# Post-norm attention with an FP4 feed-forward network: two projections swapped, a bias moved, and split scores in the stage of the weights

### Which function is being tuned?

```python
qkv = tokens @ qkv_w.T + qkv_b                # 16 heads of 16 features
q, k = rotate(q), rotate(k)                   # rotary positions
q, k = q / norm(q), k / norm(k)
attn = softmax(q @ k.T * 16 ** -0.5)
x = layernorm(x + (attn @ v) @ out_w.T + out_b)
# feed-forward, each operand quantised to FP4 in blocks of 16 and dequantised
gate, y = fp4(x) @ fp4(w_gate).T, fp4(x) @ fp4(w_up).T     # 704 features
h = silu(gate) * y
x = layernorm(x + fp4(h) @ fp4(w_down).T)
```

### Which lines change?

- In units 0 to 7 VectorE adds V's bias right behind normalising, and no longer behind the rotation.
- From unit 15 on TensorE runs the query/key projection ahead of the attention projection.
- In units 8 to 14 TensorE's list is a new one: each score block is issued in two halves, with the sum over values (`output`) of the block two back between them; the other matmuls follow at blocks 0, 4, 5 and 6.
- The high part of the transposed weights is copied by VectorE and no longer by ScalarE.

```diff
@@ block.tensor
-            def score(a, j):
+            def score(a, j, parts=(0, 1)):
...
-                for p in range(2):
+                for p in parts:
...
                 for m in range(KB // 2):
+                    if a is not None and u < C2:
+                        for j in (2 * m, 2 * m + 1):
+                            score(a, j, (0,))
+                            if j >= 2:
+                                output(a, j - 2)
+                            elif ap is not None:
+                                output(ap, KB - 2 + j)
+                            score(a, j, (1,))
+                            if j == 0:
+                                if u - 1 != W_LAST:
+                                    weight_transposes(earlier[1])
+                            if j == 4:
+                                qk_projection(ta, t3)
+                                weight_transposes(weights[0])
+                            if j == 5:
+                                attention_projection(t1)
+                            if j == 6:
+                                v_projection(ta)
+                                x_transposes(tq)
+                        if m == KB // 2 - 1 and u == W_LAST:
+                            weight_transposes(weights[1])
+                        continue
...
                     if m == 2:
                         down(t3, 0)
+                        qk_projection(ta, t3)
                         attention_projection(t1)
-                        qk_projection(ta, t3)
                         weight_transposes(weights[0])
@@ block.scalar
-            def weight_high(w):
...
-                if u - 1 != W_LAST:
-                    weight_high(earlier[1])
                 exps(a, 3)
...
                 exps(a, 6)
-                weight_high(weights[0])
                 exps(a, 7)
                 xq_high(tq)
                 square(ta)
-                if u == W_LAST:
-                    weight_high(weights[1])
@@ block.vector
-            def weight_low(w):
+            def weight_parts(w):
...
                 if w < DC:
                     columns = slice(w * P, (w + 1) * P)
+                    hi, lo = wdn_hi[:, :, columns], wdn_lo[:, :, columns]
+                    wait(dve, "pe_wd", "a", w)
+                    dve.tensor_copy(hi[:, 0:4, :], first_half(BB)).then_inc(S["vec_wd"], 1)
+                    wait(dve, "pe_wd", "b", w)
+                    dve.tensor_copy(hi[:, 4:IC, :], second_half(BC)).then_inc(S["vec_wd"], 1)
...
                 else:
                     columns = slice((w - DC) * P, (w - DC + 1) * P)
-                    wait(dve, "act_wg", "hi", w - DC)
+                    wait(dve, "pe_wg", "t", w - DC)
+                    dve.tensor_copy(wgu_hi[:, :, columns], two_chunks(BC)).then_inc(S["vec_wg"], 1)
+                    wait(dve, "vec_wg", "hi", w - DC)
                     dve.tensor_tensor(wgu_lo[:, :, columns], two_chunks(BC), wgu_hi[:, :, columns], ALU.subtract)\
                        .then_inc(S["vec_wg"], 1)
...
                 if u < ATTN:
                     normalise(before)
+                    add_v_bias(tb)
                     rotate_sine(tb)
                     split_x(ta)
...
                         rotate(dve, tb)
-                    add_v_bias(tb)
                     add_qk_bias(ta)
```

More of the change, by code:

```diff
@@ L155, in attention_and_fp4_ffn @@
             "act_xqT": ["hi"], "act_gate": ["t0", "t1"], "act_hT": ["a", "b"],
-            "act_wg": ["hi"], "act_wd": ["a", "b"],
             "vec_xs": ["lo"], "vec_qk": ["qk"], "vec_v": ["v"], "rot_s": ["rot_s"], "ssq": ["ssq"],
@@ L164, in attention_and_fp4_ffn @@
             "vec_c4": ["y", "stats", "aggr", "out"],
-            "vec_w": QUANT, "vec_wg": ["lo"], "vec_wd": ["a", "b"],
+            "vec_w": QUANT, "vec_wg": ["hi", "lo"], "vec_wd": ["hi_a", "hi_b", "a", "b"],
             "rot_c": ["rot_c"], "rot": ["rot"], "lo": ["lo_k", "lo_q"],
@@ L648, in _ @@
                 tq, t2, t3 = item(u, CQ), item(u, C2), item(u, C3)
-                weights, earlier = weights_of(u), weights_of(u - 1)
+                weights = weights_of(u)
                 if u < ATTN:
@@ L910, in weight_low @@
                     columns = slice(w * P, (w + 1) * P)
[L911 to L916, removed]
+                    hi, lo = wdn_hi[:, :, columns], wdn_lo[:, :, columns]
[3 more added lines that the diff above has]
+                    dve.tensor_copy(hi[:, 4:IC, :], second_half(BC)).then_inc(S["vec_wd"], 1)
+                    wait(dve, "vec_wd", "hi_a", w)
+                    dve.tensor_tensor(lo[:, 0:4, :], first_half(BB), hi[:, 0:4, :], ALU.subtract)\
+                       .then_inc(S["vec_wd"], 1)
+                    wait(dve, "vec_wd", "hi_b", w)
+                    dve.tensor_tensor(lo[:, 4:IC, :], second_half(BC), hi[:, 4:IC, :], ALU.subtract)\
+                       .then_inc(S["vec_wd"], 1)
                 else:
                     columns = slice((w - DC) * P, (w - DC + 1) * P)
-                    wait(dve, "act_wg", "hi", w - DC)
+                    wait(dve, "pe_wg", "t", w - DC)
+                    dve.tensor_copy(wgu_hi[:, :, columns], two_chunks(BC)).then_inc(S["vec_wg"], 1)
+                    wait(dve, "vec_wg", "hi", w - DC)
                     dve.tensor_tensor(wgu_lo[:, :, columns], two_chunks(BC), wgu_hi[:, :, columns], ALU.subtract)\
@@ L968, in _ @@
                 if u - 1 != W_LAST:
-                    weight_low(earlier[1])
+                    weight_parts(earlier[1])
                 weight_quantize(weights[0], *range(5, 8))
@@ L992, in _ @@
                 quantize_h(t2, 7)
-                weight_low(weights[0])
+                weight_parts(weights[0])
                 xqT_parts(tq)
                 if u == W_LAST:
-                    weight_low(weights[1])
+                    weight_parts(weights[1])
         @block.gpsimd
```

### Where does the old version spend its time?

The page is one execution under the profiler, slowest core; times in us unless marked ns, Lnnn a source line. Parts: engine busy times, 40 slices in busy tenths (PEclk is TensorE's granted clock), DMA queues, the critical chain, the costliest instruction groups (busy, mean ns, idle before and its releaser), DMA issues.

```text
span 1642.6 us, 30116 instructions
## 1 busy us (share of the span) xinstructions
PE 1509.6 (92%) x10402; PEld 810.8 (49%) x10402; DVE 1199.4 (73%) x2778; ACT 1322.7 (81%) x1758; POOL 884.9 (54%) x679
## 2 busy tenths in 40 slices
PE   3477789999999999999999999999999999999765
PEld 2322224555555555555555555555555555555665
DVE  4565467777777777777777777877778777666886
ACT  1178879988899888998889998898988899999321
POOL 5645546666566665666656666666665664111210
PEclk9989989999999999999999999999999999999887
DMA  3312232222222222222222222222222221111100
GB/s 99 67 43 59 62 69 63 56 65 69 66 72 56 63 69 65 73 60 59 69 66 72 55 63 69 66 72 61 58 69 66 72 58 54 40 40 39 52 23 13
DMA packets 235239, 99.22 MB, mean 60 GB/s; under 512 B 158544, under 2 KB 226256, under 8 KB 235088
## 3 DMA queue, kind: packets, MB, share of 16 engines
q1 hardware_dynamic: 234656, 96.45, 22.8%
q10 hardware_dynamic: 432, 0.85, 0.2%
HBM read 38.01 MB, written 25.69 MB: 39 GB/s over the span
## 4 chain that ended last, share of the span: by engine, by line
PE 81%; DVE 6%; ACT 6%; issue 4%; DMA 1%; SPq 1%; POOL 0%; DVEq 0%; POOLq 0%; ACTq 0%
PE bank L395 34%; PE pv L387 25%; PE scores L372 15%; ACT prob L558 4%; PE bank L401 4%; PE bank L462 3%; DMA osum<-inverse_sums 1%; ACT qk L584 1%; DVE qk L229 1%; DVE h_v L706 1%; DVE h_am L697 1%; DVE h_v L711 0%; DMA prob<-in_qkv_wT 0%; DVE h_v L709 0%; ACT h_e L606 0%
## 5 line engine op out<-in xcount | busy, mean ns | idle before, releaser
L558 ACT ACTIVATE prob<-scores 128x1024 f32<-128x1024 f32 x1024 | 994.7, 1029 | 91.9 <-PE scores L372 90.5
L387 PE MATMUL pv<-prob,vbuf 128*32 128x512 f32 x4096 | 500.1, 606 | 0.0
L1012 POOL TENSOR_TENSOR rnorm<-ssqc,mhalf 128x32 f32<-128x32 f32 x64 | 363.8, 5684 | 5.4
L372 PE MATMUL scores<-qT,kT 64*128 64x512 f16 x2048 | 328.9, 385 | 38.1 <-ACT prob L558 36.4
L1026 POOL TENSOR_TENSOR ve<-mv,epsb 128x1 f32<-128x1 f32 x128 | 68.4, 534 | 439.1 <-DVE mv L810 374.9
L372 PEld LDWEIGHTS scores<-qT,kT 64*128 64x128 f16 x2048 | 80.3, 93 | 346.7 <-ACT prob L558 258.0
L387 PEld LDWEIGHTS pv<-prob,vbuf 128*32 128x32 f32 x4096 | 107.8, 110 | 260.1 <-issue 259.9
L229 POOL TENSOR_TENSOR qk<-rot_c,qk 128x512 f16<-128x512 f32 x112 | 131.6, 1197 | 178.1 <-ACT qk L584 178.1
L395 PE MATMUL bank<-wgu_hi,xqT_hi 128*128 128x352 f32 x512 | 193.1, 377 | 18.4 <-DVE xqT_lo L832 18.4
L395 PE MATMUL bank<-wgu_hi,xqT_lo 128*128 128x352 f32 x512 | 168.8, 330 | 0.0
L395 PE MATMUL bank<-wgu_lo,xqT_hi 128*128 128x352 f32 x512 | 168.0, 328 | 0.0
(11 more groups left out here) (84 smaller groups left out, 2673.9 us busy)
## 6 DMA issues: line engine op xcount, KB each, us to landing
attn_outT<-osb SPq DMA_DIRECT2D x64, 256.0 KB, 2.0
xT_s<-in_xT SPq DMA_DIRECT2D x64, 128.0 KB, 2.2
oraw<-attn_outT SPq DMA_DIRECT2D x128, 64.0 KB
osum<-inverse_sums SPq DMA_DIRECT2D x128, 64.0 KB
xb<-in_x SPq DMA_DIRECT2D x64, 128.0 KB, 2.5
out<-y SPq DMA_DIRECT2D x64, 128.0 KB, 1.9
h<-in_gate_up_w SPq DMA_DIRECT2D x11, 128.0 KB, 2.1
kT<-qk SPq DMA_TRANSPOSE x64, 3.2
```

The source lines that it names most:

```text
L372: last = pe.matmul(scores[:, p, ab, :], kT[rows, k_pair + p, j * P:(j + 1) * P], qT[rows, q_pair + p, :], start=True, stop=True, tile_posi ...
L387: last = pe.matmul(pv[r:r + 2 * HD, :], values, prob[:, (a * KB + j) % 3, hh, :], start=j == 0, stop=j == KB - 1, tile_position=(0, r))
L558: act.activation(prob[:, (a * KB + j) % 3, 2 * p:2 * p + 2, :], scores[:, p, :, :], ACT.Exp, scale=SM_SCALE).then_inc(S["act_exp"], 1)
L1012: pool.tensor_tensor(rnorm[:, t % 2, :], ssqc[:], mhalf[:].broadcast_to([P, 2 * H]), ALU.pow)\
```

### What were the times without the change?

| | before |
|---|---|
| median of 3 runs | 1645.15 us (1644.76 to 1645.36) |
| the profiled execution | 1644.34 us, span 1642.6 us |
| TensorE (PE) busy | 1509.6 us, 92% |
| ScalarE (ACT) busy | 1322.7 us, 81% |
| VectorE (DVE) busy | 1199.4 us, 73% |
| GpSimd (POOL) busy | 884.9 us, 54% |
| mean granted clock of TensorE | 0.98 of full speed |

### What did the forecast say?

It took a closed loop to bound the first eight units, ScalarE units 8 to 14, and gapless TensorE units 16 to 63. The terms -14 - 7 + 43 = +22 us gave 1667 us, range 1638 to 1681.

### What happened to the run time?

The edit cost 0.87% of the run time.

| | before | after |
|---|---|---|
| median | 1645.04 us | 1659.62 us (1657.52 to 1660.92, 4 runs) |
| ratio | | 1.0087, 95% interval 1.0075 to 1.0099 |
| span of the profiled execution | 1642.6 us | 1655.7 us |

A forecast was written before the change was run, and what follows sets the result against it.

The forecast's parts named there:

- The swap costs about 0.9 us in each of 48 units: Units 16 to 63: TensorE idles from about 714.2 to 715.1 awaiting VectorE's read; some 0.9 us a unit, 43 us.
- V's bias right behind normalising shortens the first units: First eight units: the 10.15 us loop shortens by about 2 us a unit, 14 us over seven units.
- the loop that was to remain: First eight units: with V's bias moved, VectorE's own list and the projection close the loop; about 2 us less a unit.
- Units 8 to 14, where the weights are prepared: ScalarE sets the pace, loses two 0.41 us copies, partly lost in waiting; about 1 us a unit, 7 us in all.
- The sum of +22 us: Whole kernel: -14 - 7 + 43 = +22 us, predicted 1667 us; slower by over 0.2% had chance 0.78.
- The way to the other side: Read earlier in most units, idle about 0.3 us (14 us), gains hold: about 1635 us; faster by over 0.2%: 0.16.

### Why was the prediction right or wrong?

The main cause, outright: with the two projections swapped, TensorE stands idle about 0.9 us in each of the units 16 to 63, waiting until VectorE has read the second part of h's transposes out of the bank that the query/key projection writes. Before, the attention projection, 1.03 us and in another bank, ran in just that time. The swap alone, made in the kernel before, took it from 1644.4 to 1685.6 us, +41.2 us; the change without the swap took 1617.8 us; and with the order on TensorE as changed but VectorE's read put ahead of three of its steps the time was 1618.1 us. With 0.7 us of other matmuls moved into the gap it was 1623.2 us. The wait alone makes the loss.

- *The swap costs about 0.9 us in each of 48 units, 43 us.* Right: 41.2 us, and the mean of the units from 20 to 60 went from 22.76 to 23.64 us. That VectorE's read hangs on VectorE's earlier work, and so comes no sooner when TensorE needs it sooner, was right as well: ScalarE's high part was done at 727.26 us, and the read still ended only at 728.73.
- *V's bias right behind normalising shortens the first units by about 2 us each, 14 us in all.* The mechanism was right and the size too small: a unit went from 10.15 to 7.03 us, 3.12 us less and not 2, and by unit 7 the kernel was 20.3 us ahead. The mis-sized term is the loop that was to remain, VectorE's own list and the projection: the 2 us were an estimate, not added up from its parts. After the change, VectorE goes from the query/key bias to the end of the low part of x in 4.01 us (42.73 to 46.74), with a wait for ScalarE's squares in it, and from the start of the query/key projection to the next bias it is 2.96 us (46.80 to 49.76). V's projection has no part in this loop: its last matmul began at 44.17, and VectorE came to read it only at 45.35. In the profile after it ran faster in some of these units than in others (its matmuls began 0.12 or 0.21 us apart), and the unit took 7.03 us at either spacing.
- *Units 8 to 14, where the weights are prepared, gain about 1 us each, 7 us in all, as what leaves ScalarE turns into its wait for the normalised rows.* Right in size, 5.9 us, but in part by luck, as the gain is not spread as forecast. In unit 12 the wait grew from 1.19 to 1.96 us, and from the query/key bias of unit 11 to that of unit 12 it took 20.76 us instead of 20.54; 4.1 us of the gain lie in units 13 and 14. What makes it there stays open: between 187 and 240 us before TensorE's mean granted clock was 0.84, and 0.97 in the stretch that answers to it after (165 to 214 us), so that it may be the clock as well as the new order. The swap alone in the kernel before, whose lists are the old ones in these two units, had the low clock there again (0.87 in either) and about the same time (52.9 us for the two, 52.9 before, 48.7 after); so the runs do not part the two.
- *The sum of +22 us, 1667 us.* 1659.6 us was measured, inside the range. Of the 7 us too much, 6 are the first units.
- *The way to the other side, the read coming early in most units,* did not happen: from 300 to 1440 us there were 46 waits for it with a mean of 0.89 us (41.1 / 46).

From unit 63 to the end of the span the kernel after was 2.7 us quicker than before; this was not looked into.

### What carries over to other kernels?

Two pieces of work next to each other on a busy engine can be in their order because one hides the other's wait: before swapping them, look when the thing that the second needs is ready, as a wait that is hidden shows in no list of waits. Here, before, the read ended 0.1 us before the attention projection did (715.05 and 715.17 us). A wait uncovered once a unit is paid in every unit, and outweighs larger gains in stages that run once; measure the parts of such a change apart, since here the part that gains 26.6 us was buried under one that loses 41.2.

### What did the runs show of the hardware that was not expected?

VectorE's read of the second part of h's transposes was late in good part for one instruction ahead of it: the last step of x1's quantising took 1.39 us, where most other VectorE instructions of 128x256 take about 0.42. It ran while GpSimd computed the low parts of query and key (725.24 to 727.56 us). With the read put ahead of this step and of two steps of h's quantising, the step started at 688.12, behind the end of GpSimd's work at 688.03, and took 0.42 us. The groups from 600 to 1200 us show it for the units there, first for the change, then with the read moved (count, busy us, mean ns):

```profile
L717 DVE TENSOR_TENSOR x_v<-x_v,x_sc 128x256 f32<-128x256 f32 x26 | 35.1, 1352 | 0.0
```

```profile
L717 DVE TENSOR_TENSOR x_v<-x_v,x_sc 128x256 f32<-128x256 f32 x26 | 10.8, 415 | 0.0
```

The Trainium skill, "SBUF — State Buffer", section "SBUF: two separate sides", says that VectorE with two inputs in SBUF and a GpSimd instruction that reads SBUF take a port pair in turn, each for a whole instruction, and the other is blocked meanwhile. The traces agree for this step: it reads two tensors in SBUF and lost 0.94 us (1352 - 415 ns), while the reduction of h ahead of it, with one input, took 0.84 us in either kernel beside GpSimd. They do not agree for every GpSimd instruction: in the first units after, GpSimd's power `rnorm<-ssqc,mhalf` ran from 45.67 to 51.67 us, and in its midst, at 48.08, VectorE's product `rot_c<-qk,cosb` of 128x512, with two inputs in SBUF too, took no more than 0.69 us. There the measurement decides.

Without the 0.94 us the read would have ended at about 727.79 us (728.73 - 0.94, an estimate from these rows), before the end of the first part of down at 727.97; no run takes away this delay by itself. In the unit that was read, the move cost VectorE 0.76 us of waiting for ScalarE, and gave back the 0.94.

The matmuls of V's projection in the first units began 0.12 us apart in some units and 0.21 us in others, at the same shape, and which it was did not go with the change. In the profile after, the first four units had 0.21 and the next three 0.12; with VectorE's read moved, which leaves the lists of these units as they are after, the first seven all had 0.21; and with the swap alone, which leaves there the lists of before, four units had 0.12, where the kernel before had 0.21. It was worth little: with the new lists a unit took 7.03 us at either spacing, with the old ones 10.06 and 10.15 us. The mean granted clock in the profile was 1.00 from 60 to 80 us before, where the spacing was 0.21, and 0.83 from 40 to 60 us after, where it was 0.12, so it does not show this difference.
